# A selective-scan kernel: five drives on POOL, D's term on PE, the gate in one step on DVE, and B's rows picked from plain float32 rows

**Trace summary.** The page is one execution under the profiler, slowest core; times in us unless marked ns, Lnnn a source line. Parts: engine busy times, 40 slices in busy tenths (PEclk is TensorE's granted clock), DMA queues, the critical chain, the costliest instruction groups (busy, mean ns, idle before and its releaser), DMA issues. The chain is left out here.

```text
span 1240.2 us, 17233 instructions; the slowest of 8 cores (1219.9 to 1240.2 us)
## 1 busy us (share of the span) xinstructions
PE 1066.1 (86%) x6110; PEld 555.1 (45%) x6110; DVE 995.7 (80%) x999; ACT 697.2 (56%) x1196; POOL 511.0 (41%) x434
## 2 busy tenths in 40 slices
PE   5898988878887877679997899786789999999997
PEld 2333333333333323258887344432345555555553
DVE  0899999999999999823554989544989999999990
ACT  4654555555555553223553024512439989999997
POOL 0697989898989899800000011104520000000000
PEclk9787879898989888856998799788989999999999
DMA  5342434343534454311223700000420000000000
GB/s 125 92 88 68 102 79 102 85 105 80 103 85 100 81 102 88 67 45 18 36 40 45 225 1 0 1 0 1 104 49 2 2 10 2 1 10 2 10 2 10
DMA packets 61085, 67.17 MB, mean 54 GB/s; under 512 B 34555, under 2 KB 37320, under 8 KB 60360
## 3 DMA queue, kind: packets, MB, share of 16 engines
q1 hardware_dynamic: 60360, 65.94, 24.1%
q10 hardware_dynamic: 640, 0.13, 0.1%
HBM read 55.56 MB, written 3.67 MB: 48 GB/s over the span
## 5 line engine op out<-in xcount | busy, mean ns | idle before, releaser
L262 POOL TENSOR_TENSOR mb_weighted<-mb_states,mb_c_row 128x512 f32<-128x512 f32 x256 | 327.5, 1308 | 50.5 <-DVE mb_states L606 33.6
L461 PE MATMUL mb_y<-mb_weighted,mb_ident 128*128 128x512 f32 x512 | 289.0, 688 | 56.5 <-POOL mb_weighted L262 36.8
L1810 DVE TENSOR_REDUCE at_unit_max<-at_shared 128x1 f32<-128x1024 f32 x256 | 294.6, 1213 | 11.0 <-PE at_shared L1690 10.1
L1609 ACT ACTIVATE at_probs<-at_scores 128x512 f16<-128x512 f32 x512 | 274.6, 605 | 17.9 <-PE at_scores L1718 10.9
L606 DVE TENSOR_TENSOR_SCAN mb_states<-mb_decay,mb_carry,mb_slots 128x512 f32<-128x512 f32 x192 | 235.3, 1267 | 10.0
L461 PEld LDWEIGHTS mb_y<-mb_weighted,mb_ident 128*128 128x128 f32 x512 | 106.6, 216 | 194.5 <-POOL mb_weighted L262 80.7
L1718 PE MATMUL at_scores<-at_q_stack,at_k_stack 97*128 97x512 f16 x512 | 184.1, 382 | 0.1
L341 ACT ACTIVATE mb_slots<-mb_delta,mb_A 128x512 f32<-128x512 f32 x64 | 41.6, 682 | 221.6 <-DVE mb_states L606 221.6
L1729 PEld LDWEIGHTS at_out<-at_v_stack,at_probs 128*128 128x128 f16 x2048 | 115.6, 97 | 101.3 <-ACT at_probs L1609 31.6
L1690 PE MATMUL at_shared<-at_k_stack,at_q_stack 96*128 96x512 f16 x512 | 155.4, 385 | 3.3 <-DVE at_unit_max L1810 2.6
L1729 PE MATMUL at_out<-at_v_stack,at_probs 128*128 128x65 f16 x2048 | 143.5, 193 | 5.0 <-ACT at_summed L1616 4.3
(11 more groups left out here) (212 smaller groups left out, 1270.0 us busy)
## 6 DMA issues: line engine op xcount, KB each, us to landing
mb_c_row<-bc_rows SPq DMA_DIRECT2D x128, 256.0 KB, 3.9
mb_b_row<-bc_rows SPq DMA_DIRECT2D x32, 256.0 KB, 4.2
at_k_stack<-at_k_parts SPq DMA_DIRECT2D x24, 128.0 KB, 2.3
x<-fr_outbuf SPq DMA_DIRECT2D x16, 128.0 KB, 2.2
dk_xpad<-x SPq DMA_DIRECT2D x16, 128.0 KB
ak_sin<-in_sin_table SPq DMA_DIRECT2D x1, 2048.0 KB, 10.9
ak_cos<-in_cos_table SPq DMA_DIRECT2D x1, 2048.0 KB, 14.5
image<-mb_outbuf SPq DMA_DIRECT2D x120, 16.0 KB, 3.5
```

Source lines behind the costliest of these rows:

```text
L262: pool.tensor_tensor(weighted[:, n % 2, dt, :], states[:, dt, n, :], c_sb[:, s % C_ROWS, :], ALU.mult).then_inc(weighted_ready, 1)
L461: pe.matmul(y_ps[:, dt, :], ident_sb[:, :], weighted[:, n % 2, dt, :], start=n == 0, stop=n == STATES - 1).then_inc(summed, 1)
L1609: last = act.activation(probs[:, g % PROBS, j * T:(j + 1) * T], bank, ACT.Exp)
L1810: dve.tensor_reduce(unit_max[:, blk % 2, q_tile, span:span + 1], shared[:, bank, :], AX.X, ALU.max).then_inc(freed[bank], 1)
```

**Old kernel.**

- time before, median of 3 (range): 1241.46 us (1239.98 to 1242.62)
- the profiled execution's own time: 1242.07 us
- its span: 1240.2 us
- busy: PE, DVE, ACT, POOL: 1066.1, 995.7, 697.2, 511.0 us
- spans of the 8 cores: 1219.9 to 1240.2 us
- DVE works on the first state at, last projected chunk leaves at: 36 us, 530 us

**Reference program.**

```python
xc = silu(causal_conv(xs) + conv_b)           # 256 channels
x_dbl = xc @ x_proj_w.T                       # 8 rank columns, 16 of B, 16 of C
delta = softplus(x_dbl[..., :8] @ dt_proj_w.T + dt_proj_b)
A = -exp(A_log)
def step(hprev, inp):
    dt_t, B_t, C_t, x_t = inp
    dA = exp(dt_t[:, :, None] * A)
    hn = dA * hprev + (dt_t * x_t)[:, :, None] * B_t[:, None, :]
    y = einsum('bdn,bn->bd', hn, C_t)
    return (hn, y)
...
y = ys + xc * D
y = y * silu(zg)
out = y @ out_proj_w.T + x
```

**Modification.** Five states a chunk (2, 5, 8, 11, 14) instead of four have their drive made by POOL. PE picks the 11 other rows of B in float32 from a plain copy of the 32 rows, which is kept twice, instead of from the three bfloat16 parts; the splitting steps go. D's term enters the sum as a matmul with a diagonal matrix, ahead of the states. DVE multiplies the sum by the gate in one step over both tiles, where before DVE added D's term for each tile and POOL multiplied by the gate. DVE makes delta times x in one instruction instead of two, and each scan takes its start from the last column of the states of the chunk before, without the copy.

```diff
-    POOL_STATES = (3, 7, 11, 15)
+    POOL_STATES = (2, 5, 8, 11, 14)
...
-        pick32, pick = sb("pick32", [DTR, BC]), sb("pick", [DTR, STATES, 128], bf16)
+        pick32, pick = sb("pick32", [DTR, BC]), sb("pick", [BC, len(B_STATES), 128])
...
-        remainder = sb("remainder", [DTR, T])
-        middle = sb("middle", [DTR, T], bf16)
         rank_rows = sb("rank_rows", [DTR + RANK, T])
...
+        bc_rows_sb = sb("bc_rows", [BC, 2, T])
         pool_drive = sb("pool_drive", [128, 2, DT, T])
...
-        carry = sb("carry", [128, DT, STATES])
+        zero, diag_D = sb("zero", [128, 1]), sb("diag_D", [128, DT, 128])
...
-            def apply_gate(k, par):
-                for dt in range(DT):
-                    pool.wait_ge(skip_ready, k * DT + dt + 1)
-                    pool.wait_ge(gate_ready, k * DT + dt + 1)
-                    pool.tensor_tensor(skip[:, dt, :], skip[:, dt, :], gate[:, par, dt, :],
-                                       ALU.mult).then_inc(gated_ready, 1)
...
-                        if n == GATE_AT and not (first and par == 0):
-                            apply_gate(k - 1, 1 - par)
...
+            for i, n in enumerate(B_STATES):
+                last = act.activation(pick[:, i, :], pick32[0:BC, n:n + 1].broadcast_to([BC, 128]), ACT.Copy)
+            last.then_inc(setup_act, 1)
+            for dt in range(DT):
+                act.activation(diag_D[:, dt, :], ident_sb[:, :], ACT.Copy, scale=Dv[:, dt:dt + 1]).then_inc(setup_act, 1)
...
-                act.activation(bc_parts[:, par, :], front_ps[0:DTR, 0, :], ACT.Copy).then_inc(high_ready, 1)
-                act.wait_ge(bc_stored, 16 * k)
-                act.activation(bc_rows_sb[:, :], front_ps[0:BC, 0, :], ACT.Copy).then_inc(bc_copied, 1)
+                if k >= 2:
+                    act.wait_ge(bc_stored, 16 * (k - 1))
+                    act.wait_ge(b_filled, driven_before((k - 1) * STATES))
+                act.activation(bc_rows_sb[:, par, :], front_ps[0:BC, 0, :], ACT.Copy).then_inc(bc_copied, 1)
                 act.activation(rank_rows[DTR:DTR + RANK, :], front_ps[DTR:DTR + RANK, 0, :], ACT.Copy).then_inc(rank_ready, 1)
-
-            def take_middle(k, par):
-                act.wait_ge(remainder_ready, k + 1)
-                act.activation(middle[:, :], remainder[:, :], ACT.Copy).then_inc(middle_ready, 1)
-                act.activation(bc_parts[BC:2 * BC, par, :], remainder[BC:2 * BC, :], ACT.Copy).then_inc(parts_ready, 1)
...
-                    else:
-                        pe.wait_ge(remainder_ready, k + 1)
...
-                pe.wait_ge(parts_ready, k + 1)
-                pe.wait_ge(low_ready, k + 1)
+                pe.wait_ge(bc_copied, k + 1)
                 if s >= 2:
                     pe.wait_ge(scanned, (s - 1) * DT)
-                pe.matmul(slots[:, s % 2, DT - 1, :], pick[:, n, :], bc_parts[:, par, :], start=True,
+                pe.matmul(slots[:, s % 2, DT - 1, :], pick[:, B_STATES.index(n), :], bc_rows_sb[:, par, :], start=True,
                           stop=True).then_inc(b_filled, 1)
 
             def sum_states(product):
 
                 s, dt = divmod(product, DT)
                 k, n = divmod(s, STATES)
-                if n == 0 and k:
-                    pe.wait_ge(skip_ready, (k - 1) * DT + dt + 1)
+                if n == 0:
+                    if k:
+                        pe.wait_ge(gated_ready, k)
+                    pe.wait_ge(conv_ready, k * DT + dt + 1)
+                    pe.matmul(y_ps[:, dt, :], diag_D[:, dt, :], conv_out[:, k % 2, dt, :], start=True, stop=False)
                 pe.wait_ge(weighted_ready, product + 1)
-                pe.matmul(y_ps[:, dt, :], ident_sb[:, :], weighted[:, n % 2, dt, :], start=n == 0,
+                pe.matmul(y_ps[:, dt, :], ident_sb[:, :], weighted[:, n % 2, dt, :], start=False,
                           stop=n == STATES - 1).then_inc(summed, 1)
 
...
-            def take_remainder(k, par):
-                dve.wait_ge(high_ready, k + 1)
-                dve.wait_ge(bc_copied, k + 1)
-                dve.wait_ge(parts_ready, k)
-                dve.tensor_tensor(remainder[:, :], front_ps[0:DTR, 0, :], bc_parts[:, par, :],
-                                  ALU.subtract).then_inc(remainder_ready, 1)
-
-            def take_low(k, par):
-                dve.wait_ge(middle_ready, k + 1)
-                dve.tensor_tensor(bc_parts[2 * BC:DTR, par, :], remainder[2 * BC:DTR, :], middle[2 * BC:DTR, :],
-                                  ALU.subtract).then_inc(low_ready, 1)
-
             def make_du(k, par):
-                for dt in range(DT):
-                    dve.wait_ge(delta_ready, k * DT + dt + 1)
-                    dve.wait_ge(conv_ready, k * DT + dt + 1)
-                    dve.tensor_tensor(du[:, par, dt, :], delta[:, par, dt, :], conv_out[:, par, dt, :],
-                                      ALU.mult).then_inc(du_ready, 1)
-
-            def add_skip(k, par):
-
-                for dt in range(DT):
-                    dve.wait_ge(summed, (k + 1) * STATES * DT - (DT - 1 - dt))
-                    dve.wait_ge(out_ps, k)
-                    dve.scalar_tensor_tensor(skip[:, dt, :], conv_out[:, par, dt, :], Dv[:, dt:dt + 1], y_ps[:, dt, :],
-                                             ALU.mult, ALU.add).then_inc(skip_ready, 1)
+                dve.wait_ge(delta_ready, (k + 1) * DT)
+                dve.wait_ge(conv_ready, (k + 1) * DT)
+                dve.tensor_tensor(du[:, par, :, :], delta[:, par, :, :], conv_out[:, par, :, :],
+                                  ALU.mult).then_inc(du_ready, DT)
+
+            def apply_gate(k, par):
+
+                dve.wait_ge(summed, (k + 1) * STATES * DT)
+                dve.wait_ge(gate_ready, (k + 1) * DT)
+                dve.wait_ge(out_ps, k)
+                dve.tensor_tensor(skip[:, :, :], y_ps[:, :, :], gate[:, par, :, :], ALU.mult).then_inc(gated_ready, 1)
...
+                            if k:
+                                dve.wait_ge(scanned, (s - STATES) * DT + dt + 1)
+                            carry = states[:, dt, n, T - 1:T] if k else zero[:, :]
                             dve.tensor_tensor_scan(out=states[:, dt, n, :], data0=factors[:, dt, :],
-                                                   data1=drives[:, dt, :], initial=carry[:, dt, n:n + 1],
+                                                   data1=drives[:, dt, :], initial=carry,
                                                    op0=ALU.mult, op1=ALU.add).then_inc(scanned, 1)
```

More of the change, by code:

```diff
@@ L46, in driven_before @@
         return s - pooled_before(s)
+    B_STATES = [n for n in range(STATES) if n not in POOL_STATES]
     DRIVEN = [s for s in range(UNITS) if not pooled(s)]
@@ L76, in mamba_phase @@
         taps_row = gate[:, 1, :, :].rearrange("p a t -> p (a t)").rearrange("p (k d) -> p k d", k=CONV)
-        bc_parts = sb("bc_parts", [DTR, 2, T], bf16)
-        remainder = sb("remainder", [DTR, T])
-        middle = sb("middle", [DTR, T], bf16)
         rank_rows = sb("rank_rows", [DTR + RANK, T])
@@ L84, in mamba_phase @@
         c_sb, b_sb = sb("c_row", [128, C_ROWS, T]), sb("b_row", [128, 2, T])
-        bc_rows_sb = sb("bc_rows", [BC, T])
+        bc_rows_sb = sb("bc_rows", [BC, 2, T])
         pool_drive = sb("pool_drive", [128, 2, DT, T])
@@ L103, in mamba_phase @@
         conv_ps, conv_ready, gate_ps, gate_ready = sem("conv_ps"), sem("conv_ready"), sem("gate_ps"), sem("gate_ready")
-        bc_ps, high_ready, rank_ready = sem("bc_ps"), sem("high_ready"), sem("rank_ready")
-        remainder_ready, middle_ready, parts_ready = sem("remainder_ready"), sem("middle_ready"), sem("parts_ready")
-        low_ready = sem("low_ready")
+        bc_ps, rank_ready = sem("bc_ps"), sem("rank_ready")
         dt_ps, abs_ready, exp_ready, log_ready = sem("dt_ps"), sem("abs_ready"), sem("exp_ready"), sem("log_ready")
@@ L115, in mamba_phase @@
             sem("drive_ready"), sem("pool_drive_ready"), sem("scanned"), sem("weighted_ready"), sem("summed"))
-        carried = sem("carried")
-        skip_ready, gated_ready, out_ps, out_ready = sem("skip_ready"), sem("gated_ready"), sem("out_ps"), sem("out_ready")
+        zeroed = sem("zeroed")
+        gated_ready, out_ps, out_ready = sem("gated_ready"), sem("out_ps"), sem("out_ready")
         block = ctx.enter_context(nc.Block())
@@ L129, in mamba_phase @@
         SUM_LAG = 3
-        SKIP_AT, GATE_AT, PROJECT_AT, FINISH_AT = 1, 1, 3, 5
-        SILU_AT, SILU_GATE_AT, BC_AT, HIGH_AT, REMAINDER_AT, MIDDLE_AT, LOW_AT, DT_AT = 2, 3, 4, 5, 6, 7, 7, 7
+        SKIP_AT, PROJECT_AT, FINISH_AT = 1, 3, 5
+        SILU_AT, SILU_GATE_AT, BC_AT, HIGH_AT, DT_AT = 2, 3, 4, 5, 7
         SOFTPLUS_AT, LOG_AT, DELTA_AT, DU_AT = 8, 9, 10, 12
@@ L171, in store_rows @@
                 sp.wait_ge(bc_copied, k + 1)
-                sp.dma_start(bc_dram[k % 2, :, :], bc_rows_sb[:, :]).then_inc(bc_stored, 16)
```

(30 more changed lines are left out.)

**Forecast.** DVE was taken to bound the scan as long as PE can follow, which the first three chunks would not allow. Some 14 us lost, less 2 to 3 us at the end, gave 1252 us, range 1219 to 1280 us.

**Effect.** Slower: a run takes 2.9% more time than it did.

| | before | changed |
|---|---|---|
| median (range) of all runs on one chip | 1241.46 us (1239.98 to 1296.54) | 1280.99 us (1276.6 to 1344.95) |
| ratio to the kernel before | | 1.0294, 95% interval 1.028 to 1.0308 |
| profiled execution, its own time | 1242.07 us | 1280.99 us |
| last projected chunk leaves DVE at (core 0) | 529.8 us | 580.0 us |
| from there to the end (core 0) | 710 us | 696 us |

The change made the kernel 2.9% slower. Executions in which the cores of one die ran at a lower clock (one of five before, two of five of the changed kernel) are not in the ratio; the others of each kernel lie within 0.4% of each other. On core 0 the scan became 50 us longer, and 14 us came back behind it.

What follows compares the result with a forecast made beforehand.

Steps and rivals of the forecast that it cites:

- DVE bounds the scan, and loses 2.9 us of work a chunk.: On DVE in the scan: each chunk loses a drive (1.21 us), the remainder (0.66) and the low part (0.99), 2.9 us.
- PE gets 8.5 us more work a chunk.: On PE: twelve picks at 0.22 us become eleven at 0.86, plus two D products; 8.5 us per chunk at full clock.
- In the late chunks that fits (57 to 58 us each): Late chunks of the scan: PE can follow DVE, chunks take 57 to 58 us, 2 to 3 us won per chunk.
- The sum of the chunks.: Whole scan: first three chunks lose 2 to 9 us each, late ones win 2 to 3; some 14 us lost in all.
- 2 to 3 us won at the end.: Behind the last chunk: skip and gate get shorter, taking an estimated 2 to 3 us off the loss.

**Why the prediction was wrong.**

The direction was right, the size not: 1252 us was forecast, with a range up to 1280, and 1281.0 was measured: 39.5 us more than before in place of some 11.

**The main cause of the outcome.** DVE now waits for PE: 64.5 us for rows of B on core 0, where it was 5.6 us. On top of that its product of delta and x (du) stands behind POOL, 19.4 us more in all. Against this stand 26.9 us of work less, and the scan ended 50.2 us later. In a late chunk (the mean of the four between the third and the seventh output, core 0) it is 6.7 us of waits for rows and 4.6 us of du more, 3.4 us of work less, and the chunk grew by 7.9 us, from 60.7 to 68.7. Three single edits of the changed kernel each took a part of that back in a late chunk: rows picked in bfloat16 4.0 us, POOL standing still until du is made 3.6 us, D's two products left out 2.0 us. Together that is 9.6 of the 11.3 us of costs. They are not quite separate: with POOL standing still du lost 4.9 us and the waits for rows grew by 1.2. PE works off one fixed order with little room left, and what lengthens its work or keeps it from working is paid by DVE at the next pick. Put alone into the kernel before, the float32 picks also used up what they save on DVE: a late chunk took 61.6 to 64.5 us on the eight cores, and du was long in some chunks. The fifth drive on POOL and the gate on DVE were not tried alone. PE waited 2.4 us a late chunk for the gate, and 3.0 us before for the step in its place, so the gate shows no new cost there.

**DVE bounds the scan, and loses 2.9 us of work a chunk.** Right: it lost 26.9 / 8 = 3.4 us, with the carry copy and the gate counted too.

**PE gets 8.5 us more work a chunk.** Too small. The price of a pick was taken from a float32 product of 104 and 128 rows in the kernel before, 0.86 us. A pick of 32 rows holds PE for 1.05 us, and the products around it lose about 0.2 us more. Over the four late chunks PE is busy 48.6 us a chunk before and 60.2 us now, both at a mean granted clock of 0.91: 11.6 us more, where the forecast's 8.5 us comes to 9.3 us at that clock. The Trainium skill, "TensorE: Matmul & The Clock Gate", section "Why this matters for your kernels", says that a single matmul over 32 rows takes the same time as one over 128; here, between 128-row products, it took 1.05 us against 0.86, and the measurement decides. The Trainium skill, "TensorEngine Tiling (Array Packing)", section "Key Properties", says that changing the tiling mode drains TensorE. That would fit the 0.2 us around each pick, but no run here tried the same pick with 128 rows, so it is not shown. The two rows over those chunks (busy us of PE, PEld, DVE, ACT, POOL, then clock, DMA share, GB/s), before and changed:

```profile
245.40:488.40 243.00, 194.33 (x414) 77.14 (x412) 236.40 (x210) 125.45 (x198) 224.24 (x179) 0.91 0.42 93
```

```profile
265.90:540.50 274.60, 240.79 (x469) 86.03 (x467) 242.61 (x185) 118.94 (x185) 218.78 (x178) 0.91 0.31 85
```

**"In the late chunks that fits (57 to 58 us each)."** This is the step that failed. The late chunks took 67 to 70 us, as long as the early ones, at a mean granted clock of 0.91. The forecast compared PE's work with DVE's as two sums, 55 us (at a clock of 0.95) and 57 us, and let PE stand still for 2 us a chunk while DVE gates the sum. PE's work was 60.2 us, and it stood still for 8.4 us: 2.4 us for the gate, as forecast, 1.7 us for POOL's products, and 4.4 us for a scan to free the PSUM slot of the next pick, held up by du. 60.2 + 8.4 is the chunk. With POOL standing still until du is made, the 4.4 us fell to 0.05 us. The kernel before could have warned: there PE stood still 12.2 us of a 60.7 us chunk, 9.2 us of it for POOL and for scans, which the forecast counted as free.

**The sum of the chunks.** Three early chunks at 2 to 9 us lost and five late ones at 2 to 3 us won give anything from 9 us won to 17 us lost. The 14 us lost that the forecast took from it lie near the upper end, and nothing in it says why. The early chunks came out nearly as forecast on core 0 (70.6 and 67.2 us between the first three outputs, in 62 to 70), so the miss lies in the late ones.

**The product of delta and x (du) was put at nothing.** The forecast has no term for it. It took 7.2 us or more in five chunks of eight on core 0. Halving it again didn't help (1274.4 us, a ratio of 1.0257), and joined in the kernel before it took 1.55 us; with POOL made to stand still for it, it took 2.3 us. In the kernel before with the float32 picks alone it took 6.8 us and more in some chunks of five of the eight cores, in two halves and with four drives on POOL, and in the changed kernel with bfloat16 picks it took 7.65 us. So the wait needs neither the joined du nor the fifth drive nor, in the changed kernel, the long picks; it depends on how POOL's queue meets du. What decides whether du comes in behind the next POOL instruction or only when POOL has none left is open.

**2 to 3 us won at the end.** Right: from the second last to the last chunk's output 39.5 us in place of 41.5.

**What hid part of the loss.** On core 0 the stages behind the scan took 696 us in place of 710. The busy time of the first 100 us behind the scan (PE, PEld, DVE, ACT, POOL, clock, DMA share, GB/s), kernel before, core 0:

```profile
540.00:640.00 100.00, 99.46 (x1097) 86.70 (x1093) 44.04 (x51) 45.92 (x75) 0.00 (x0) 0.79 0.23 36
```

Changed kernel, core 0:

```profile
593.00:693.00 100.00, 99.46 (x1321) 87.48 (x1319) 53.60 (x63) 54.44 (x88) 0.00 (x0) 0.97 0.28 38
```

PE is full in both, and at the granted clock of 0.97 it did 1321 matmul instructions where it did 1097 at 0.79. In the kernel before four of the eight cores had such a low clock there (core 2 had 0.97), and they are the ones that set its time. 50 - 14 = 36 us is the loss on core 0, where 39.5 us was measured between the medians. No run here shows what chose those cores, so that part of the time is luck for the comparison: the change cost the scan more than the time of the kernel says.

**What to carry to other kernels.**

Work moved from the bounding engine to one at 80% busy is priced by the order in which that engine has to do it: add its new work and the stretches in which it is kept waiting (both can be read from the trace before), and ask whether the sum still fits in the chunk. And compare edits by a steady stretch at a like clock: here the clock of the first 120 us of the scan moved its end by some 10 us. Price an operation in the shape it will have, between the neighbours it will have. And a DVE instruction with both inputs in SBUF beside a POOL that works without gaps wants a place where POOL waits.

**What the runs showed of the hardware.**

- A DVE product with both inputs in SBUF, 1.2 us long, waited behind POOL for as little as the rest of one instruction (1.5 us in all, 1.55 us in the kernel before with the joined du) or until POOL had no instruction left (7.2 us, and about 7.65 us with bfloat16 picks). Made in two halves, it was the first half that waited (6.7 us). POOL's own instructions kept their 1.25 us meanwhile.
- A 32-row float32 product over 512 columns between 128-row ones held PE for 1.05 us and made its neighbours about 0.2 us longer together, against 0.86 us for a 104- or 128-row one; in bfloat16 it was 0.31 us with 32 rows and 0.22 us with 96.
- Two float32 products of 0.96 us a chunk taken from a PE that was busy for 60 of 69 us made the chunk 2.0 us shorter; 8.2 us of busy time less, with the picks in bfloat16, made it 4.0 us shorter.
- After PE had stood still for 4.1 us, its granted clock was 0.50 (1.2 GHz) for the next 4 us, and a pick held it for 1.97 us in place of 1.05.
